# A token's decays loaded by four transfers, and key work moved one tile later, in a recurrent transformer layer

## The chip, the cores and the metric

The kernel runs on one core of a Trainium2 chip. A core has TensorE (PE, matrix products; PEld is its weight load), VectorE (DVE), ScalarE (ACT), GpSimd (POOL) and SyncE (SP, which here only issues DMA transfers), and 16 DMA engines that move data between the chip's memory (HBM) and the core's SBUF. The engines run independent instruction streams and wait for one another by semaphores. The metric is the device time of one execution in microseconds; 1083.39 us is the median of three runs before the change.

## The reference

Images become patch tokens, a recurrent cell runs over 38 tokens of each image, and an attention and a mixture-of-experts layer follow. The change touches the token front and the cell. Cut to these, the reference computes:

```python
h = layernorm(patches @ W + pos) * gamma + beta          # 32 images, 38 tokens, E = 256
x = layernorm(h)
xp = silu(x @ W_in.T)
k, v, q = (proj(xp, W) for W in (W_k, W_v, W_q))         # 8 heads of 32
beta = sigmoid(proj(xp, W_beta) + b_beta)                # the decays
S = zeros(32, 8, 32, 32)
for t in range(38):
    kn = k[t] / (norm(k[t]) + 1e-6)                      # normalised keys
    delta = v[t] - S @ kn
    S = tanh(beta[t] * S + outer(delta, kn))
    Sq = S @ q[t]
    out[t] = Sq * silu(Sq)
h = h + out @ W_out.T                                    # then attention and experts
```

## The kernel before

The work runs in stages; each ends with a barrier of all engines. Only the first two are touched.

**The front** (`front_stage`) takes the tokens in NT = 10 tiles of 128 rows: 4 tokens of 32 images, where rows are ordered by group of 8 images (n), token, image. Per tile PE multiplies the patches (`tokens`), turns the normalised rows (`turn`), forms the cell's input (`cell_input`), keys and queries (`keys_queries`) and values and decays (`values`). DVE adds positions and takes the statistics (`sums`, `tokens`); POOL raises the variance to the power -0.5 (`deviation`), since no square root is used, and likewise the norm of the keys (`norms`). The engines' loops over i are software pipelines: in round i an engine works on tile i for the token norm, on tile i-2 for keys and queries, on tile i-3 for values and decays. The order of calls in each loop is the order in which the engine runs them; nothing reorders them, and an instruction whose wait is open holds everything behind it on its engine.

In the loop before, DVE runs `keys(i-2)` as one piece: sum of the squares (L283), turned queries (L286), then, once POOL's `norms` are there, reciprocal (L288), scaled keys (L291), their turn (L295) and the spread into a block layout by group, `keys_by_group` (L298). ACT spreads the queries (L364). Decays go from DVE (bias, L309) to ACT (tanh of the half, L378) to POOL (0.5 x + 0.5, L431) and by DMA to HBM (`beta_rows`, L147). The values are split into three bf16 parts: ACT (`part0`, L374), DVE (`rest0`, L316), ACT (`part1`, L382), POOL (`part2`, L436), and go to `v_rows` (L149).

**The scan** (`scan_stage`) runs the 38 tokens one after another. State: two halves a = 0, 1 of 128 partitions x 1024, where partition 32 n + j is row j of group n, and the 1024 are 4 images x 8 heads x 32. Per token and half: POOL multiplies state and decays (L545), PE forms the state's product with the keys (L604) on top of minus the values (L599), DVE masks it to `delta` (L585), PE forms the outer product (L622), DVE subtracts it (L590), ACT takes the tanh (L552). One step later PE forms the outputs (L612), ACT copies them to `o_buf` (L565; before it writes, it waits until the store of two tokens ago has landed), and SP stores them to `o_full` (L505) and loads the wanted blocks back (L510).

The decays of a token are 32 rows of 256 numbers in HBM: 8 KB to a group. Each of the 32 partitions of a group needs all of its group's 8 KB, so a load reads each group's row 32 times: 128 rows of 8 KB, 1 MB a token. `load_beta` did this by one transfer whose source has the dimensions 4 groups, 32 copies (step 0), 2048 numbers. SP issues in the order: values and decays of token t+3 (once step t-1 has used their buffers), store of token t-2, wait for the store of token t-3, load of its blocks. Four buffers (AHEAD) hold values and decays. All transfers of SP stand in one queue. Tokens 0 and 1 are loaded in the front, tokens 2 and 3 at the scan's start behind twelve loads of later weights (L501).

Of the kernel before, what the change touches and what calls it, by code (L numbers as in the profile page):

```python
# [16 lines left out]
E = 256  # L17
# [6 lines left out]
NH_CELL, NCELL = 8, 32  # L24
B4 = P // NCELL
B8 = IMAGES // B4
# [8 lines left out]
NT = -(-TOKENS // P)  # L35
STEPS = P // IMAGES
LAST = T - STEPS * (NT - 1)
AHEAD = 4
# [28 lines left out]
def steps_in(m):  # L67

    return min(STEPS, T - STEPS * m)
# [16 lines left out]

def load_beta(sp, beta_rows, beta, t, s, beta_in):

    groups = beta_rows[t // STEPS, :, t % STEPS].rearrange("n (a b) e -> n a (b e)", a=1).broadcast_to([B4, NCELL, B8 * E])
    sp.dma_start(beta[s][:], groups).then_inc(beta_in[s], 16)  # L90


def front_stage(nc, d, ps, h_all, ident, later, kbd, qbd, v_rows, beta_rows, vrow, beta, S, o_all, zeroed, row_in,
# [10 lines left out]
    with Mem(nc, "front") as m:  # L104
# [144 lines left out]
        @block.vector  # L249
        def _(dve):  # L250
            def sums(i):
                s, k = i % 2, min(i, 1)
                dve.wait_ge(add_ready, i + 1)
                dve.wait_ge(xw_done, i + 1)
                dve.tensor_tensor(h_all[:, i], ps[:, XW + s, 0:E], add[:, i % RING], ALU.add).then_inc(h_ready, 1)
                dve.wait_ge(h_ready, i + 1)
                dve.bn_stats(stats[:, s, 0], h_all[:, i]).then_inc(st_ready, 1)
                dve.wait_ge(st_ready, 2 * i + 1)
                dve.bn_aggr(mv[:, s, 0], stats[:, s, 0]).then_inc(mv_ready, 1)
                dve.wait_ge(mv_ready, 2 * i + 1)  # L260
                dve.scalar_tensor_tensor(out=scaled[:, s], in0=h_all[:, i], scalar=mv[:, s, 0, 0:1], in1=gamma[:, k],
                                         op0=ALU.subtract, op1=ALU.mult).then_inc(g_ready, 1)

            def tokens(i):
                s, k = i % 2, min(i, 1)
                dve.wait_ge(g_ready, i + 1)
                dve.wait_ge(rs_ready, 2 * i + 1)
                dve.scalar_tensor_tensor(out=h_all[:, i], in0=scaled[:, s], scalar=rs[:, s, 0:1], in1=shift[:, k],
                                         op0=ALU.mult, op1=ALU.add).then_inc(h0_ready, 1)
                dve.wait_ge(h0_ready, i + 1)  # L270
                dve.bn_stats(stats[:, s, 1], h_all[:, i]).then_inc(st_ready, 1)
                dve.wait_ge(st_ready, 2 * i + 2)
                if i >= 2:
                    dve.wait_ge(z_ready, i - 1)
                dve.bn_aggr(mv[:, s, 1], stats[:, s, 1]).then_inc(mv_ready, 1)

            def by_token(t, s):
                return t[:, s].rearrange("q (x h) -> q h x", h=NH_CELL)

            def keys(i):  # L280
                s = i % 2
                dve.wait_ge(sq_ready, i + 1)
                dve.tensor_reduce(ss[:, s], sq[:, s].rearrange("p (h j) -> p h j", h=NH_CELL), AX.X, ALU.add).then_inc(ss_ready, 1)  # L283
                if i >= 2:
                    dve.wait_ge(q_out, i - 1)
                dve.transpose(by_token(qT, s), ps[:, KQ + s, E:]).then_inc(qt_ready, 1)  # L286
                dve.wait_ge(nrm_ready, i + 1)
                dve.reciprocal(kr[:, s, 1], kr[:, s, 0]).then_inc(rn_ready, 1)  # L288
                dve.wait_ge(rn_ready, i + 1)
                per_head = kr[:, s, 1].rearrange("p (h a) -> p h a", a=1).broadcast_to([P, NH_CELL, NCELL])  # L290
                dve.tensor_tensor(kn[:, s].rearrange("p (h j) -> p h j", h=NH_CELL),  # L291
                                  ps[:, KQ + s, 0:E].rearrange("p (h j) -> p h j", h=NH_CELL), per_head, ALU.mult
                                  ).then_inc(kn_ready, 1)
                dve.wait_ge(kn_ready, i + 1)
                dve.transpose(by_token(kT, s), kn[:, s]).then_inc(kt_ready, 1)  # L295
                dve.wait_ge(kt_ready, i + 1)
                rows = steps_in(i) * B8
                dve.tensor_tensor(kbd[:, STEPS * i:STEPS * i + steps_in(i)].rearrange("q s b n h -> q (s b) n h"),  # L298
                                  kT[:, s, 0:rows * NH_CELL].rearrange("q (x a h) -> q x a h", a=1, h=NH_CELL).broadcast_to(
                                      [P, rows, B4, NH_CELL]),  # L300
                                  own[:].rearrange("q (x n h) -> q x n h", x=1, h=1).broadcast_to([P, rows, B4, NH_CELL]),
                                  ALU.mult).then_inc(k_out, 1)

            def biased(i):
                s = i % V
                dve.wait_ge(vb_done, i + 1)
                if i >= V:
                    dve.wait_ge(b_out[s], 16 * (i // V))
                dve.tensor_tensor(vb[:, s], ps[:, VB + i % 2, E:], bb[:], ALU.add).then_inc(bx_ready, 1)  # L309

            def rest0(i):
                s = i % V
                dve.wait_ge(p0_ready, i + 1)
                if i >= V:
                    dve.wait_ge(p2_ready, i - V + 1)
                dve.tensor_tensor(rest[:, s], ps[:, VB + i % 2, 0:E], parts[:, s, 0], ALU.subtract).then_inc(r1_ready, 1)  # L316

            dve.wait_ge(tab_in, 48)
            for i in range(NT + 3):
                if i >= 3:  # L320
                    if i == 3:
                        dve.wait_ge(wp_in, 64)
                    biased(i - 3)
                if i < NT:
                    sums(i)
                if i >= 3:
                    rest0(i - 3)
                if i < NT:
                    tokens(i)
                if 2 <= i < NT + 2:  # L330
                    keys(i - 2)

        @block.scalar
        def _(act):
# [34 lines left out]
            def part0(i):  # L369
                s = i % V  # L370
                act.wait_ge(bx_ready, i + 1)
                if i >= V:
                    act.wait_ge(v_out[s], 16 * (i // V))
                act.activation(parts[:, s, 0], ps[:, VB + i % 2, 0:E], ACT.Copy).then_inc(p0_ready, 1)  # L374

            def decays(i):
                act.wait_ge(bx_ready, i + 1)
                act.activation(vb[:, i % V], vb[:, i % V], ACT.Tanh, scale=0.5).then_inc(bt_ready, 1)  # L378

            def part1(i):  # L380
                act.wait_ge(r1_ready, i + 1)
                act.activation(parts[:, i % V, 1], rest[:, i % V], ACT.Copy).then_inc(p1_ready, 1)  # L382

            for i in range(NT + 3):
                if 1 <= i < NT + 1:
                    copy_out(i - 1)
                if i >= 3:
                    part0(i - 3)
                    decays(i - 3)
                if 2 <= i < NT + 2:  # L390
                    squares(i - 2)
                if i >= 3:
                    part1(i - 3)
                if 1 <= i < NT + 1:
                    silu(i - 1)
                if i < NT:
                    normalised(i)
                if i == 2:
                    act.wait_ge(wp_in, 64)
                if 2 <= i < NT + 2:  # L400
                    queries(i - 2)

        @block.gpsimd
        def _(pool):
# [24 lines left out]
            def decays(i):  # L429
                pool.wait_ge(bt_ready, i + 1)  # L430
                pool.tensor_scalar(vb[:, i % V], vb[:, i % V], 0.5, 0.5, ALU.mult, ALU.add).then_inc(b_ready, 1)  # L431
# [12 lines left out]
            pool.wait_ge(power_ready, 2)  # L444
            added(0)
            for i in range(NT + 3):
                if i + 1 < NT:
                    added(i + 1)
                if i < NT:
                    deviation(i, 0)  # L450
                    deviation(i, 1)
                    offset(i)
                if i >= 3:
                    decays(i - 3)
                    part2(i - 3)
                if 2 <= i < NT + 2:
                    norms(i - 2)


def same_head(o_full, t):  # L460
# [6 lines left out]
def scan_stage(nc, d, ps, kbd, qbd, v_rows, beta_rows, o_full, o_all, vrow, beta, S, ident, const, const_in,  # L467
# [10 lines left out]
    with Mem(nc, "scan") as m:  # L478
# [59 lines left out]
        @block.gpsimd  # L538
        def _(pool):
            for t in range(T):  # L540
                pool.wait_ge(beta_in[t % AHEAD], 16 * (t // AHEAD + 1))
                for a in range(2):
                    if t >= 1:
                        pool.wait_ge(s_ready[a], t)
                    pool.tensor_tensor(Tb[a][:], beta[t % AHEAD][:, HALF * W * a:HALF * W * (a + 1)], S[a][:], ALU.mult  # L545
                                       ).then_inc(t_ready[a], 1)
# [1129 lines left out]
```

## Time and profile before

| | |
|---|---|
| timed, median of 3 runs | 1083.39 us (1083.36 to 1085.43) |
| the profiled execution | 1080.05 us, span 1078.3 us |
| front, 0 to about 126 us | PE 86.6 us busy in 125, clock 0.89 |
| scan, about 128 to 560 us | PE clock 0.70, DMA share 0.32 between 182 and 560 us |
| attention and others, 600 to 740 us | PE 116.8 us busy in 140 |
| experts, 740 to 1060 us | PE 246.0 us busy in 320 |

The span is the time from the first to the last instruction of the core; the execution's own time is a little longer. "Clock" is the share of TensorE's full speed that was granted, 1.0 being 2.4 GHz and 0.5 being 1.2 GHz; values between are means. "DMA share" is the mean busy share of the core's 16 DMA engines. Busy shares are means over stages with different limits, so what a change in a stage is worth is read from that stage's own rows.

### The profile page before, as it was taken

How to read it: one execution, taken by the hardware profiler on the slowest of the kernel's cores; microseconds unless marked ns; L12 is line 12 of the kernel's file. 1: busy time of each engine (PE TensorE's matmuls, PEld its weight loads, DVE VectorE, ACT ScalarE, POOL GpSimd, SP SyncE). 2: the span in 40 equal slices, each digit the busy share in tenths (PEclk: the TensorE clock that was granted, in tenths of full speed). 3: DMA queues.
4: the chain of work that ended last, by engine and by line, in shares of the span. 5: the costliest groups of instructions: out<-in, count | busy, mean ns of one | idle time of the engine just before them, and what ended most of it. 6: DMA issues, size and time to landing. Idle time of an engine off the chain costs nothing. (4 is left out here: it accounts for less than half of the span.)

```text
span 1078.3 us, 13389 instructions
## 1 busy us (share of the span) xinstructions
PE 713.6 (66%) x4580; PEld 431.5 (40%) x4581; DVE 361.1 (33%) x743; ACT 290.4 (27%) x593; POOL 351.7 (33%) x339
## 2 busy tenths in 40 slices
PE   6886553555565564655646968886506999999960
PEld 4553221122121221222224747775404666766640
DVE  2565421223222232232336246674510111111113
ACT  1433321222222222222246014452202222222210
POOL 3545433444344343443430266650060000000016
PEclk9988665667677666676777889999557999999995
DMA  7222323333333333333333000000971110000104
GB/s 247 77 78 78 99 102 120 127 123 121 129 121 128 122 121 128 122 127 124 129 92 104 1 11 2 0 0 29 428 291 33 36 31 29 29 29 29 34 25 136
DMA packets 56924, 102.24 MB, mean 95 GB/s; under 512 B 15888, under 2 KB 45360, under 8 KB 51888
## 3 DMA queue, kind: packets, MB, share of 16 engines
q1 hardware_dynamic: 54960, 96.42, 24.5%
q0 software_dynamic: 1920, 5.25, 1.5%
q8 instruction: 26, 0.43, 0.2%
q14 instruction: 18, 0.15, 0.0%
HBM read 77.39 MB, written 24.25 MB: 94 GB/s over the span
## 5 line engine op out<-in xcount | busy, mean ns | idle before, releaser
L545 POOL TENSOR_TENSOR new_state<-beta,state 128x1024 f32<-128x1024 f32 x76 | 178.8, 2355 | 249.7 <-ACT state L552 226.1
L612 PE MATMUL ps<-state,queries_by_group 128*32 128x256 f32 x608 | 74.1, 577 | 174.5 <-ACT o_buf L565 173.3
L590 DVE TENSOR_TENSOR new_state<-new_state,ps 128x1024 f32<-128x1024 f32 x76 | 92.8, 1221 | 285.9 <-PE ps L622 270.4
L552 ACT ACTIVATE state<-new_state 128x1024 f32<-128x1024 f32 x76 | 80.0, 1053 | 118.9 <-DVE new_state L590 118.9
L612 PEld LDWEIGHTS ps<-state,queries_by_group 128*32 128x32 f32 x608 | 21.7, 150 | 208.6 <-ACT o_buf L565 189.5
L1502 POOL DMA_INDIRECT y_rows<-y_slots,slot_hi x10 | 10.1, 1006 | 239.7 <-PEq L57 237.0
L622 PE MATMUL ps<-delta,keys_turned 32*128 32x256 f32 x608 | 80.1, 609 | 7.4 <-DVE delta L585 5.8
L1460 DVE TENSOR_TENSOR hidden<-ps,gate 128x352 f32<-128x352 f32 x52 | 27.3, 525 | 165.3 <-ACT gate L1444 165.3
L1404 PE MATMUL ps<-expert_wd,hiddenT 128*128 (+1 forms) x312 | 76.8, 388 | 1.0 <-ACT hiddenT L1437 1.0
L565 ACT ACTIVATE o_buf<-ps 128x512 f32<-128x512 f32 x38 | 22.6, 596 | 201.0 <-DMA o_full<-o_buf 200.3
L1391 PE MATMUL ps<-expert_wg,xT_tile 128*128 x208 | 71.5, 467 | 0.6 <-ACT xT_tile L1428 0.6
L1391 PE MATMUL ps<-expert_wu,xT_tile 128*128 x208 | 70.6, 462 | 0.0
L604 PE MATMUL ps<-state,keys_by_group 128*32 128x256 f32 x608 | 64.7, 508 | 0.0
L1404 PEld LDWEIGHTS ps<-expert_wd,hiddenT 128*128 128x128 f32 (+1 forms) x312 | 55.1, 189 | 15.5 <-issue 9.9
L622 PEld LDWEIGHTS ps<-delta,keys_turned 32*128 32x128 f32 x608 | 35.1, 270 | 63.3 <-issue 63.3
L964 POOL TENSOR_TENSOR k_masked<-k_rot,head_mask_t 128x304 f32<-128x304 f32 x64 | 50.8, 826 | 0.0
L1391 PEld LDWEIGHTS ps<-expert_wu,xT_tile 128*128 128x128 f32 x208 | 40.0, 192 | 22.6 <-issue 1.0
L1444 ACT ACTIVATE gate<-ps 128x352 f32<-128x352 f32 x52 | 24.1, 464 | 90.0 <-PE ps L1391 90.0
L1391 PEld LDWEIGHTS ps<-expert_wg,xT_tile 128*128 128x128 f32 x208 | 38.0, 193 | 18.0 <-issue 1.7
L585 DVE TENSOR_TENSOR delta<-ps,same_head 128x256 f32<-128x256 f32 x76 | 32.0, 421 | 23.4 <-PE ps L604 23.1
L1435 ACT ACTIVATE hiddenT<-ps 128x640 f32<-128x640 f32 x26 | 18.3, 704 | 79.0 <-PE ps L1382 79.0
L1369 PE MATMUL ps<-ident,x_tile 128*128 128x128 f32 x52 | 10.2, 279 | 38.6 <-DMA x_tile<-x_slots 38.6
(204 smaller groups left out, 1098.1 us busy)
## 6 DMA issues: line engine op xcount, KB each, us to landing
beta<-beta_rows SPq DMA_DIRECT2D x38, 1024.0 KB
o_full<-o_buf SPq DMA_DIRECT2D x38, 256.0 KB, 16.9
expert_wd<-in_wd SPq DMA_DIRECT2D x1, 6144.0 KB
expert_wg<-in_wg SPq DMA_DIRECT2D x8, 704.0 KB
expert_wu<-in_wu SPq DMA_DIRECT2D x8, 704.0 KB
tok_x<-in_xT SPq DMA_DIRECT2D x10, 384.0 KB, 5.0
x_slots<-empty_slot SPq DMA_DIRECT2D x1, 3328.0 KB, 11.8
x_tile<-x_slots SPq DMA_DIRECT2D x26, 128.0 KB, 2.1
```

The lines of the kernel that those rows point to most:

```text
L545: pool.tensor_tensor(Tb[a][:], beta[t % AHEAD][:, HALF * W * a:HALF * W * (a + 1)], S[a][:], ALU.mult).then_inc(t_ready[a], 1)
L552: act.activation(S[a][:], Tb[a][:], ACT.Tanh).then_inc(s_ready[a], 1)
L585: dve.tensor_tensor(blocks(D[a][:]), blocks(ps[:, R + a, 0:W]), mask[:].rearrange("q (h i) -> q h i", i=1).broadcast_to([P, NH_CELL, NCELL ...
L590: dve.tensor_tensor(tb, tb, ps[:, U:U + HALF, W * a:W * a + W], ALU.subtract).then_inc(a_ready[a], 1)
L604: mm = pe.matmul(ps[32 * b:32 * b + 32, R + a, 0:W], columns(kbd, t, HALF * a + b), S[a][:, W * b:W * b + W], start=False, stop=True)
L612: mm = pe.matmul(ps[32 * b:32 * b + 32, O, W * a:W * a + W], columns(qbd, t, HALF * a + b), S[a][:, W * b:W * b + W], start=True, stop=True)
L622: mm = pe.matmul(ps[:, U + b, W * a:W * a + W], kts[rows, t % 2, a, :], D[a][rows, :], start=True, stop=True)
L964: mul = pool.tensor_tensor(km[:, s, c, k], keys.broadcast_to([P, HG, T]), mask.broadcast_to([P, HG, T]), ALU.mult)
L1391: mm = pe.matmul(ps[:, bank + k, 0:HALF], xT[:, s, i * P:(i + 1) * P], w[:, ds(e, 1), i, k * HALF:(k + 1) * HALF].rearrange("q a n -> q (a ...
L1404: mm = pe.matmul(ps[:, Y, 0:E], hT[0:w, 1 - s, j, :], wd[0:w, ds(e, 1), j, :].rearrange("q a n -> q (a n)"), start=(j == 0), stop=(j == FULL))
L1444: act.activation(g[:, s, k * HALF:(k + 1) * HALF], ps[:, G + k, 0:HALF], ACT.Silu).then_inc(g_ready, 1)
L1460: dve.tensor_tensor(h[:, s, k * HALF:(k + 1) * HALF], ps[:, U + k, 0:HALF], g[:, s, k * HALF:(k + 1) * HALF], ALU.mult).then_inc(h_ready, 1)
```

## The change

The decays of a token are loaded by four transfers, one for each group, into that group's 32 partitions; POOL's wait counts four times 16. In the front `keys` is cut in three: `squares_queries` stays in the round of tile i-2, while reciprocal, scaled keys and their turn (`turned`) and the spread by group (`by_group`) move to the next round, with the values of the same tile; `rest0` stands behind `biased`; ACT and POOL put that tile's work at the start of their rounds, and POOL's third part stands between the two `deviation`s.

```diff
-    groups = beta_rows[t // STEPS, :, t % STEPS].rearrange("n (a b) e -> n a (b e)", a=1).broadcast_to([B4, NCELL, B8 * E])
-    sp.dma_start(beta[s][:], groups).then_inc(beta_in[s], 16)
+    for n in range(B4):
+        group = beta_rows[t // STEPS, n, t % STEPS].rearrange("(a b) e -> a (b e)", a=1).broadcast_to([NCELL, B8 * E])
+        sp.dma_start(beta[s][NCELL * n:NCELL * (n + 1), :], group).then_inc(beta_in[s], 16)
...
-            def keys(i):
+            def squares_queries(i):
...
                 dve.transpose(by_token(qT, s), ps[:, KQ + s, E:]).then_inc(qt_ready, 1)
+
+            def turned(i):
+                s = i % 2
                 dve.wait_ge(nrm_ready, i + 1)
...
                 dve.transpose(by_token(kT, s), kn[:, s]).then_inc(kt_ready, 1)
+
+            def by_group(i):
+                s = i % 2
                 dve.wait_ge(kt_ready, i + 1)
...
                     biased(i - 3)
+                    rest0(i - 3)
+                    turned(i - 3)
                 if i < NT:
                     sums(i)
                 if i >= 3:
-                    rest0(i - 3)
+                    by_group(i - 3)
                 if i < NT:
                     tokens(i)
                 if 2 <= i < NT + 2:
-                    keys(i - 2)
+                    squares_queries(i - 2)
...
             for i in range(NT + 3):
+                if i >= 3:
+                    if i == 3:
+                        act.wait_ge(wp_in, 64)
+                    part0(i - 3)
+                    decays(i - 3)
+                    queries(i - 3)
+                    part1(i - 3)
                 if 1 <= i < NT + 1:
                     copy_out(i - 1)
-                if i >= 3:
-                    part0(i - 3)
-                    decays(i - 3)
                 if 2 <= i < NT + 2:
                     squares(i - 2)
-                if i >= 3:
-                    part1(i - 3)
...
-                if i == 2:
-                    act.wait_ge(wp_in, 64)
-                if 2 <= i < NT + 2:
-                    queries(i - 2)
...
             for i in range(NT + 3):
+                if i >= 3:
+                    norms(i - 3)
+                    decays(i - 3)
                 if i + 1 < NT:
                     added(i + 1)
                 if i < NT:
                     deviation(i, 0)
+                if i >= 3:
+                    part2(i - 3)
+                if i < NT:
                     deviation(i, 1)
                     offset(i)
-                if i >= 3:
-                    decays(i - 3)
-                    part2(i - 3)
-                if 2 <= i < NT + 2:
-                    norms(i - 2)
...
-                pool.wait_ge(beta_in[t % AHEAD], 16 * (t // AHEAD + 1))
+                pool.wait_ge(beta_in[t % AHEAD], 16 * B4 * (t // AHEAD + 1))
```

On DVE, in the middle of the front, a round before runs like this, from a tile's sum of squares (`k_ss`) on; `keys_by_group` is the spread keys, `betas` the decays with their bias, `tok_scaled` the token rows on their way to being normalised:

```order
L283 TENSOR_REDUCE k_ss<-k_squares 128x8
L286 STREAM_TRANSPOSE q_turned<-ps 128x8x32
L288 RECIPROCAL k_norm<-k_norm 128x8
L291 TENSOR_TENSOR k_normed<-ps,k_norm 128x256
L295 STREAM_TRANSPOSE k_turned<-k_normed 128x8x32
L298 TENSOR_TENSOR keys_by_group<-k_turned,own_group 128x1024
L309 TENSOR_TENSOR betas<-ps,b_beta_t 128x256
L255 TENSOR_TENSOR h_all<-ps,tok_pos 128x256
L257 BN_STATS tok_stats<-h_all 128x6
L259 BN_AGGR tok_mv<-tok_stats 128x2
L261 SCALAR_TENSOR_TENSOR tok_scaled<-h_all,tok_mv,tok_gamma 128x256
L316 TENSOR_TENSOR v_rest<-ps,v_parts 128x256
```

and after the change, at the same place:

```order
L284 TENSOR_REDUCE k_ss<-k_squares 128x8
L287 STREAM_TRANSPOSE q_turned<-ps 128x8x32
L316 TENSOR_TENSOR betas<-ps,b_beta_t 128x256
L323 TENSOR_TENSOR v_rest<-ps,v_parts 128x256
L292 RECIPROCAL k_norm<-k_norm 128x8
L295 TENSOR_TENSOR k_normed<-ps,k_norm 128x256
L299 STREAM_TRANSPOSE k_turned<-k_normed 128x8x32
L256 TENSOR_TENSOR h_all<-ps,tok_pos 128x256
L258 BN_STATS tok_stats<-h_all 128x6
L260 BN_AGGR tok_mv<-tok_stats 128x2
L262 SCALAR_TENSOR_TENSOR tok_scaled<-h_all,tok_mv,tok_gamma 128x256
L305 TENSOR_TENSOR keys_by_group<-k_turned,own_group 128x1024
```

`betas` and `v_rest` have moved ahead of the reciprocal, and `keys_by_group` behind `tok_scaled`.

On POOL, one round of the front before, where `tok_rs` is the power of the variance and `k_root` that of the keys' squares:

```order
L413 TENSOR_SCALAR tok_ve<-tok_mv 128x1
L415 TENSOR_TENSOR tok_rs<-tok_ve,exponents 128x1
L413 TENSOR_SCALAR tok_ve<-tok_mv 128x1
L415 TENSOR_TENSOR tok_rs<-tok_ve,exponents 128x1
L420 TENSOR_SCALAR tok_nb<-tok_mv,tok_rs 128x1
L431 TENSOR_SCALAR betas<-betas 128x256
L436 TENSOR_TENSOR v_parts<-v_rest,v_parts 128x256
L425 TENSOR_TENSOR k_root<-k_ss,exponents 128x8
L427 TENSOR_SCALAR k_norm<-k_root 128x8
```

and after:

```order
L420 TENSOR_SCALAR tok_ve<-tok_mv 128x1
L422 TENSOR_TENSOR tok_rs<-tok_ve,exponents 128x1
L443 TENSOR_TENSOR v_parts<-v_rest,v_parts 128x256
L420 TENSOR_SCALAR tok_ve<-tok_mv 128x1
L422 TENSOR_TENSOR tok_rs<-tok_ve,exponents 128x1
L427 TENSOR_SCALAR tok_nb<-tok_mv,tok_rs 128x1
L432 TENSOR_TENSOR k_root<-k_ss,exponents 128x8
L434 TENSOR_SCALAR k_norm<-k_root 128x8
L438 TENSOR_SCALAR betas<-betas 128x256
```

The keys' power now follows `tok_nb` at once; the decays come behind it, and the third part of the values stands between the two powers of the tokens.

## Rows read from the trace of the kernel before

**Rows 1.** The busy time of two stages: the front and most of the scan.

```profile
core 0: us, PE busy (x) PEld busy (x) DVE busy (x) ACT busy (x) POOL busy (x), PEclk, DMA share, GB/s
0.00:125.00 125.00, 86.64 (x300) 55.68 (x301) 65.52 (x150) 43.89 (x112) 59.18 (x108) 0.89 0.33 109
...
182.00:560.00 378.00, 212.84 (x1772) 80.28 (x1772) 108.43 (x135) 99.52 (x138) 157.79 (x67) 0.70 0.32 122
```

**Rows 2.** Waits from 200 to 500 us: who waited for whom, us, times, longest.

```profile
ACT o_buf L565 <- DMA o_full<-o_buf: 155.2, 27, 6.7
```

**Rows 3.** Timeline of SP's queue in one step: start, duration, what.

```profile
307.30 3.21 SPq L90 DMA_DIRECT2D beta<-beta_rows  x1
...
317.42 0.33 SPq L510 DMA_DIRECT2D xh_all<-o_full  x1
...
318.58 4.43 SPq L90 DMA_DIRECT2D beta<-beta_rows  x1
```

**Rows 4.** Busy time of two short stretches, columns as in rows 1.

```profile
4.00:14.00 10.00, 7.38 (x22) 5.86 (x23) 1.52 (x4) 0.00 (x0) 1.97 (x3) 1.00 1.01 360
...
144.00:148.00 4.00, 0.00 (x0) 0.00 (x0) 0.00 (x0) 0.00 (x0) 0.00 (x0) 0.66 0.25 99
```

**Rows 5.** Timeline of DVE and POOL in the front, two tiles and the end.

```profile
77.59 0.42 DVE L309 TENSOR_TENSOR betas<-ps,b_beta_t 128x256 f32<-128x256 f32 x1
...
77.92 0.41 DVE L255 TENSOR_TENSOR h_all<-ps,tok_pos 128x256 f32<-128x256 f32 x1
...
78.83 0.18 DVE L259 BATCH_NORM_AGGREGATE tok_mv<-tok_stats 128x2 f32<-128x6 f32 x1
...
80.37 0.48 DVE L268 SCALAR_TENSOR_TENSOR h_all<-tok_scaled,tok_rs,tok_beta 128x256 f32<-128x256 f32 x1 [0.50 <-POOL tok_rs L415]
...
82.81 0.41 POOL L431 TENSOR_SCALAR betas<-betas 128x256 f32<-128x256 f32 x1
...
83.81 1.66 POOL L425 TENSOR_TENSOR k_root<-k_ss,exponents 128x8 f32<-128x8 f32 x1
...
85.85 0.20 DVE L288 RECIPROCAL k_norm<-k_norm 128x8 f32<-128x8 f32 x1 [3.46 <-POOL k_norm L427]
...
87.22 1.23 DVE L298 TENSOR_TENSOR keys_by_group<-k_turned,own_group 128x1024 f32<-128x1024 f32 x1
...
88.70 0.41 DVE L255 TENSOR_TENSOR h_all<-ps,tok_pos 128x256 f32<-128x256 f32 x1
...
109.90 0.42 DVE L309 TENSOR_TENSOR betas<-ps,b_beta_t 128x256 f32<-128x256 f32 x1
...
116.94 0.42 DVE L309 TENSOR_TENSOR betas<-ps,b_beta_t 128x256 f32<-128x256 f32 x1
```

**Rows 6.** DMA queue, 300 to 311.26 us: packets, MB, share of 16 engines.

```profile
q1 hardware_dynamic: 775, 1.38, 32.4%
```

**Rows 7.** Timeline of the scan's first tokens.

```profile
128.20 4.65 POOL L545 TENSOR_TENSOR new_state<-beta,state 128x1024 f32<-128x1024 f32 x2 [2.32 <-POOLq L57]
...
132.36 1.22 DVE L590 TENSOR_TENSOR new_state<-new_state,ps 128x1024 f32<-128x1024 f32 x1 [1.44 <-PE ps L622]
...
134.78 0.52 SPq L90 DMA_DIRECT2D beta<-beta_rows  x1
...
138.99 1.22 DVE L590 TENSOR_TENSOR new_state<-new_state,ps 128x1024 f32<-128x1024 f32 x1 [1.26 <-PE ps L622]
```

**Rows 8.** Timeline of the scan's last tokens.

```profile
549.65 1.22 DVE L590 TENSOR_TENSOR new_state<-new_state,ps 128x1024 f32<-128x1024 f32 x1 [0.87 <-PE ps L622]
...
554.51 1.22 DVE L590 TENSOR_TENSOR new_state<-new_state,ps 128x1024 f32<-128x1024 f32 x1 [0.88 <-PE ps L622]
...
557.58 0.60 ACT L565 ACTIVATE o_buf<-ps 128x512 f32<-128x512 f32 x1 [0.76 <-PE ps L612]
```

**Rows 9.** Busy time of four late microseconds, columns as in rows 1.

```profile
549.00:553.00 4.00, 3.50 (x49) 1.46 (x49) 2.48 (x3) 1.81 (x3) 3.33 (x2) 1.00 0.27 78
```

**Rows 10.** The tile `o_full`: its stores and loads, from issue to landing.

```profile
DMA to landing us min/median/max: 1.8/11.5/24.5
```

## The prediction, made before the result was known

> **What bounds the kernel now.** I read four views in this order. First, busy time by stage: the scan (182 to 560 us) holds a third of the span, PE is busy 213 of its 378 us, POOL 158, DVE 108, ACT 100, and the granted clock is 0.70 [rows 1]. So no engine is full there, and the engine shares alone do not say what the scan waits for. Second, the waits in the scan: the copy of the outputs, `o_buf<-ps` on ACT, waited 155 us in 27 times for the DMA `o_full<-o_buf` [rows 2]. That is a transfer with a small size (256 KB); the reader is to ask what it stands behind. Third, SP's own queue: one token's decays take 3.21 us to issue, SP then stands until an older store has landed (317.42), and the next token's decays are issued at 318.58, 11.28 us after these at 307.30 [rows 3]. A step takes 11.28 us. Fourth, the DMA share. From 144 to 148 us no compute engine works at all, one decays transfer is under way, and the share is 0.25 at 99 GB/s; in 4 to 14 us, where rows of 128 partitions are loaded, it is 1.01 at 360 GB/s [rows 4]. A share of 0.25 is 4 of 16 engines: the decays' source has a leading dimension of 4 groups, and each group's 32 copies go through one engine. At 99 GB/s the 1024 KB (1.049 MB) take 10.6 us. That nearly fills the 11.28 us step; the store, which shares those engines, comes last. So the scan is bound by four DMA engines, and twelve idle beside them.
>
> The front (0 to about 126 us) is bound by a loop through POOL and DVE: 10.78 us from one tile's `h_all` (77.92) to the next (88.70) [rows 5].
>
> **The change, part by part.** The sum is made against the profiled execution, 1080.05 us for a span of 1078.3. The median of the timed runs is 3.3 us higher, 1083.39.
>
> *Decays by four transfers.* Each now has 32 rows as its slowest dimension on both sides, like the many-row loads that ran at a share of 1.01. I take it that all 16 engines carry it. In one step of 11.26 us the queue kept 16 engines 32.4% busy [rows 6], which is 58.4 engine-us; the decays are 4 x 10.6 = 42.4 of them, the rest 16.0, or 1.0 us on each of 16. At one engine's 99/4 = 24.8 GB/s, sixteen move 1.049 MB in 2.65 us: 3.65 us of DMA per step, if nothing collides. If each transfer of 32 partitions gets half of that rate, 5.3 + 1.0 = 6.3 us. No row of before shows such a transfer, so both ends stay in the range.
>
> A page speaks for that upper end. The Trainium skill, "SBUF — State Buffer", section "Door 1: The DMA port swizzle", says that 32 neighbouring partitions reach 8 of 16 ports, about 218 GB/s, and that two transfers on disjoint partitions serialise. By it 1.049 MB would take an estimated 4.8 us and a step's DMA 5.8. No row here shows it.
>
> SP pays for three more issues. An issue with room in the queue took 0.52 us [rows 7]; four are 2.1 us, less than the 3.21 the one costs now while it waits for room. No gain or loss: SP's other work per step hides it.
>
> *What is late next.* With DMA out of the way the step is the compute chain. At full clock the subtractions `new_state<-new_state,ps` of the last tokens, when all decays had been loaded, go from 549.65 to 554.51 in two halves [rows 8]: 4.86 us per step. POOL's two multiplications take 4.65 of it [rows 7], so POOL, the chain DVE-PE-DVE, and state to state are within a few per cent of one another. At the low clock, in the first tokens, the same distance from 132.36 to 138.99 is 6.63 us per step [rows 7]. Which clock holds? In 549 to 553 us, with PE busy 3.50 of 4.0, the clock was 1.00, 2.4 GHz [rows 9]; the 0.70 of the scan comes with a wait of 5.7 us (155/27) in each step. I take the full clock and add 5% for loops that have no slack against each other: 5.1 us.
>
> Sum for the scan: now from the first multiplication, 128.20 [rows 7], to the end of the last output copy, 557.58 + 0.60 [rows 8], 430.0 us. After: 38 x 5.1 = 193.8; two first steps at the low clock, 2 x (6.63 - 4.86) = 3.5; the last subtraction to the end, 558.18 - 554.51 = 3.7; and a wait for the third token's decays. These are issued 6.6 us into the scan (134.78), behind twelve weight loads [rows 7]; four issues, 2.65 to 5.3 us of transfer and the shortest landing of this queue, 1.8 us [rows 10], give 13 to 16 us, and the second step ends at 13.3: 0 to 3 us, I take 2. Together 203.0, a gain of 227. The bounds: 4.86 per step gives 236, 6.3 gives 181, 6.63 gives 169.
>
> *The front.* The loop from `h_all` to `h_all` is now: POOL scales the decays and forms the third part (82.81 to 83.81, 1.00 us) before the norms; DVE adds the bias before `h_all` (77.59 to 77.92, 0.33); and from `BATCH_NORM_AGGREGATE` at 78.83 DVE waits for POOL's power until 80.37, 1.54 us, with little in between [rows 5]. In the new order the first two stand beside the chain, and the 1.2 us `keys_by_group`, which stood before `h_all` on the chain, fills the wait: it begins when the aggregate (0.18) and `tok_scaled` (0.48, as the like operation at 80.37) are through, 0.66 us on, and the power is ready when it ends. So 1.00 + 0.33 + (1.54 - 0.66) = 2.2 us per tile, 8.6 instead of 10.78. Seven tiles run in this loop: 15.5. The last three, without new tokens, take 7.04 each (109.90 to 116.94) [rows 5]. Their chain after the change is the norms (83.81 to 85.85, 2.04), `k_norm` to `keys_by_group` (85.85 to 87.22, 1.37), that product, 1.23, and a sum of squares, some 0.5: 5.2 us, 1.8 less each, 5.4. Front: 21 us. What is late next is PE: 86.6 us busy for ten tiles at clock 0.89 [rows 1] is 8.7 per tile, 7.7 at full clock. If the clock falls PE takes the loop, and the gain is 15 or less; no engine of the loop gets an instruction more, so I see no loss. Range 8 to 24.
>
> Total: 1080.05 - 227 - 21 = 832. The timed median may stand some 1 to 3 us above its profiled execution, as now; I forecast 833.
>
> **The rivals.**
> 1. *DMA stays the bound, at half rate.* For: nothing in the trace shows 16 engines writing 32 partitions. Against: loads run three tokens ahead, so only the mean rate counts. 38 x (6.3 - 5.1) = 46 more: 879. Chance 0.17.
> 2. *PE at the low clock in the scan.* For: the scan's matmuls are small and the clock stood at 0.70. Against: 1.00 in 549 to 553. 38 x (6.63 - 5.1) = 58 more: 891. Chance 0.07.
> 3. *The transfers do not spread:* each still rides on few engines. Then the scan stays and the front alone counts: 1059. Chance 0.05. For the spread stands the Trainium skill, "DMA: Bandwidth & Descriptors", section "Rules for kernel authors": the number of engines is set by the slowest dimension that is not 1, and a leading dimension under 16 confines a transfer to that many. The trace agrees for 4, with the share of 0.25; by this rule 32 rows use all 16, and the sum stands at 833.
> 4. *Slower: sixteen engines read the same 8 KB.* Now each row of decays feeds one engine, at 24.8 GB/s. In the new form one row feeds 16 at a time. If it can give only what two engines draw, 50 GB/s, a token's decays take 21 us, the scan gains 38 x (21 - 11.3) = 370, and the time is 1080 + 370 - 21, about 1430. It turns slower than before where a row gives less than 93 GB/s (1.049 MB in 11.28 us). Nothing shows such a limit. Chance 0.03.
>
> **How the numbers follow.** The forecast, a scan step of 4.86 to 5.6 us, has 0.68 and a range of its own of 816 to 853 (5.6 adds 19). To hold 8 in 10 the range takes in the half-rate case: 812 to 888. Left out are the most of the low clock, the cases 3 and 4, and a little below. About 0.2% (2 us) is what a measurement of this kernel can tell from no change. Faster: all but case 4 and a sliver, 0.95; same 0.02; slower 0.03.
>
> **What would show it.** Right: the DMA share in the scan well above 0.33, ACT's wait for `o_full<-o_buf` gone, multiplications on POOL nearly end to end, POOL busy over 90% of the scan, clock near 1.00 there, `h_all` 8.6 us apart. Half rate shows as a DMA share near 1 and POOL still waiting on ACT behind a store; the low clock as PE busy all through with granted clock 0.5; no spread as a share of 0.25 in a stretch with decays alone. The forecast is wrong if the scan's step is over 5.6 us or the front's loop over 9.5.

## The result: 881 us, inside the range but not by the mechanism held likeliest

The changed kernel takes 880.97 us (median of 4 runs, 875.79 to 896.84) against 1084.41 for the kernel before in the same series: a ratio of 0.810, 95% interval 0.806 to 0.814. A second series gave 880.37 us (872.96 to 895.04), ratio 0.807 (0.801 to 0.812). The rows below are those of the second series' profiled execution, 881.32 us with a span of 879.5, because the first series' profile was its longest run. Against the profiled execution before that is 198.7 us less, where 248 had been forecast (227 + 21).

Busy time by stage, the columns as in [rows 1]:

```profile
0.00:112.00 112.00, 82.63 (x300) 51.94 (x301) 66.78 (x150) 42.85 (x112) 65.61 (x109) 0.95 0.40 124
160.00:310.00 150.00, 113.93 (x1252) 46.18 (x1251) 75.20 (x96) 69.73 (x97) 113.74 (x49) 0.89 0.98 225
```

The scan's DMA share is 0.98 instead of 0.32, so all 16 engines carry the decays. But they move 225 GB/s, and no compute engine is full: PE 113.9 and POOL 113.7 of 150 us. The clock is 0.89 where 1.00 had been expected. The scan still waits for DMA, now for sixteen engines instead of four.

POOL's multiplications (count, min/median/max ns, first and last start) and ACT's output copies, in two views by line:

```profile
L553 POOL TENSOR_TENSOR new_state<-beta,state x76: 2337/2360/2378, 112.1 to 351.5; 128x1024 f32<-128x1024 f32 x76
```

```profile
L573 ACT ACTIVATE o_buf<-ps x38: 578/597/599, 125.7 to 357.5; 128x512 f32<-128x512 f32 x38
```

From the first half of token 0 to the second half of token 37 are 37.5 steps: (351.5 - 112.1) / 37.5 = 6.38 us per step. The first multiplication stands at 112.1 instead of 128.20 [rows 7], so the front gave 16.1 us. The scan runs from 112.1 to 358.1, 246.0 us instead of 430.0 [rows 7, 8]: it gave 184.0. 16.1 and 184.0 are 200.1; 1.4 us of that were lost again behind the scan.

The waits from 160 to 340 us (total, times, longest), the answer to [rows 2]:

```profile
POOL new_state L553 <- ACT state L560: 41.8, 48, 1.6
ACT o_buf L573 <- DMA o_full<-o_buf: 35.1, 28, 2.2
```

The wait for the store has shrunk from 5.7 us per step to 35.1/28 = 1.25, and is still there; POOL stands idle behind ACT, which stands behind the store. That is the pattern that the prediction had named for half rate.

SP's queue over two steps, the answer to [rows 3]:

```profile
222.83 1.81 SPq L91 DMA_DIRECT2D beta<-beta_rows  x4
...
229.25 2.97 SPq L91 DMA_DIRECT2D beta<-beta_rows  x4
```

Four issues take 1.81 us where the queue has room, 2.97 where it has not, 6.42 us apart: SP is not the bound.

The queue from 160 to 340 us (packets, MB, share of 16 engines), the answer to [rows 6]:

```profile
q1 hardware_dynamic: 24133, 40.35, 97.7%
```

40.35 MB in 180 us are 1.43 MB per step of 6.38 us, hardly more than the 1.38 MB of [rows 6]. The same bytes now take 6.38 x 0.98 = 6.25 us of all 16 engines per step; before they took 32.4% of 11.26, 3.65 us. So nearly the same bytes cost the engines 1.7 times as much time.

The DMA packets in the traces, each one piece that one engine moves, say which bytes. From 160 to 310 us a packet of 8 KB, which is one partition's decays of one token, took 311 ns in the median before and takes 605 now (mean 570). Added up over the packets of that stretch, the decays hold all 16 engines for about 4.7 us per step and everything else for 1.6.

One tile of the front on DVE and POOL, the answer to [rows 5]:

```profile
69.35 0.41 DVE L256 TENSOR_TENSOR h_all<-ps,tok_pos 128x256 f32<-128x256 f32 x1
...
70.47 0.48 DVE L262 SCALAR_TENSOR_TENSOR tok_scaled<-h_all,tok_mv,tok_gamma 128x256 f32<-128x256 f32 x1
70.52 0.51 POOL L420 TENSOR_SCALAR tok_ve<-tok_mv 128x1 f32<-128x1 f32 x1 [1.22 <-DVE tok_mv L260]
70.87 1.22 DVE L305 TENSOR_TENSOR keys_by_group<-k_turned,own_group 128x1024 f32<-128x1024 f32 x1
71.11 1.41 POOL L422 TENSOR_TENSOR tok_rs<-tok_ve,exponents 128x1 f32<-128x1 f32 x1
72.49 0.66 POOL L443 TENSOR_TENSOR v_parts<-v_rest,v_parts 128x256 bf16<-128x256 f32 x1
72.62 0.81 DVE L269 SCALAR_TENSOR_TENSOR h_all<-tok_scaled,tok_rs,tok_beta 128x256 f32<-128x256 f32 x1 [0.53 <-POOL tok_rs L422]
...
74.03 0.39 DVE L284 TENSOR_REDUCE k_ss<-k_squares 128x8 f32<-128x256 f32 x1
74.20 0.22 POOL L420 TENSOR_SCALAR tok_ve<-tok_mv 128x1 f32<-128x1 f32 x1 [1.05 <-DVE tok_mv L276]
...
74.50 0.57 POOL L422 TENSOR_TENSOR tok_rs<-tok_ve,exponents 128x1 f32<-128x1 f32 x1
...
78.62 0.40 DVE L256 TENSOR_TENSOR h_all<-ps,tok_pos 128x256 f32<-128x256 f32 x1
```

The power on POOL in the same place before:

```profile
79.69 0.57 POOL L415 TENSOR_TENSOR tok_rs<-tok_ve,exponents 128x1 f32<-128x1 f32 x1
```

A tile takes 78.62 - 69.35 = 9.27 us, not the forecast 8.6. The same power on 128x1 takes 0.57 us at 74.50 and 1.41 at 71.11, where DVE's `keys_by_group` runs beside it and ends at 72.09. Then DVE's L269 takes 0.81 us instead of 0.48, beside POOL's `part2` (72.49 to 73.15). Where the two engines were put side by side, one of the two instructions takes longer: POOL's power beside `keys_by_group`, which keeps its 1.22 us, and DVE's L269 beside `part2`, which keeps its 0.66. Both DVE instructions read two tensors from SBUF.

### The profile page after: what moved, and what is told of

Same layout as the page of the kernel before. It is cut to its first block and busy times, and to the rows that moved or that the text cites. A ratio compares the mean times of both kernels' runs of the same rounds, so it can differ in the third digit from the quotient of the medians.

```text
span 895.0 us, 13503 instructions
## 1 busy us (share of the span) xinstructions
PE 667.3 (75%) x4580; PEld 418.5 (47%) x4581; DVE 361.7 (40%) x743; ACT 290.3 (32%) x593; POOL 357.3 (40%) x339
## 5 line engine op out<-in xcount | busy, mean ns | idle before, releaser
L620 PE MATMUL ps<-state,queries_by_group 128*32 128x256 f32 x608 | 55.8, 444 | 49.4 <-ACT o_buf L573 48.1
L630 PE MATMUL ps<-delta,keys_turned 32*128 32x256 f32 x608 | 64.4, 496 | 14.4 <-DVE delta L593 13.4
L612 PE MATMUL ps<-state,keys_by_group 128*32 128x256 f32 x608 | 55.1, 439 | 0.0
L630 PEld LDWEIGHTS ps<-delta,keys_turned 32*128 32x128 f32 x608 | 28.9, 215 | 55.5 <-issue 55.5
L620 PEld LDWEIGHTS ps<-state,queries_by_group 128*32 128x32 f32 x608 | 18.0, 122 | 76.5 <-ACT o_buf L573 63.3
L573 ACT ACTIVATE o_buf<-ps 128x512 f32<-128x512 f32 x38 | 22.7, 596 | 55.4 <-DMA o_full<-o_buf 54.6
L1169 POOL DMA_INDIRECT x_slots<-xh_all,slot_hi x10 | 10.0, 1001 | 70.1 <-DVE slot_lo L1309 67.4
```

Of the source, the lines that this page charges most:

```text
L573: act.activation(obuf[:, t % 2].rearrange("q a m -> q (a m)"), ps[:, O, :], ACT.Copy).then_inc(o_out, 1)
L612: mm = pe.matmul(ps[32 * b:32 * b + 32, R + a, 0:W], columns(kbd, t, HALF * a + b), S[a][:, W * b:W * b + W], start=False, stop=True)
L620: mm = pe.matmul(ps[32 * b:32 * b + 32, O, W * a:W * a + W], columns(qbd, t, HALF * a + b), S[a][:, W * b:W * b + W], start=True, stop=True)
L630: mm = pe.matmul(ps[:, U + b, W * a:W * a + W], kts[rows, t % 2, a, :], D[a][rows, :], start=True, stop=True)
```

## The experiments

Step means (last less first start of POOL's multiplication, over 37.5) are of one profiled execution each; ratios are to the kernel before in the same series, with 95% intervals. The profiled executions lie within 5 us of their medians, except for the rows stored four times (873.02 us) and the stores on a queue of their own (850.93 us), whose steps are 0.2 to 0.3 us too long and too short if the whole difference lies in the scan.

| kernel | median us | ratio | step us |
|---|---|---|---|
| changed, again | 880.37 | 0.807 (0.801 to 0.812) | 6.38 |
| the load alone | 898.29 | 0.828 (0.824 to 0.832) | 6.32 |
| the front alone | 1069.70 | 0.987 (0.982 to 0.992) | 11.41 |
| own HBM row for each partition | 875.11 | 0.807 (0.804 to 0.809) | 6.26 |
| one transfer, 128 partitions | 841.86 | 0.776 (0.774 to 0.778) | 5.29 |
| rows stored four times | 862.71 | 0.795 (0.794 to 0.797) | 5.78 |
| order 0, 2, 1, 3 | 858.02 | 0.790 (0.786 to 0.793) | 5.84 |
| order 0, 2, 3, 1 | 875.90 | 0.806 (0.803 to 0.809) | 6.27 |
| two queues | 879.03 | 0.808 (0.804 to 0.811) | 6.14 |
| keys with one SBUF input | 875.87 | 0.807 (0.804 to 0.810) | |
| order 0, 2, 1, 3 and one-input keys | 854.29 | 0.786 (0.783 to 0.789) | 5.82 |
| the same, stores on a queue of their own | 858.14 | 0.792 (0.789 to 0.795) | 5.69 |

**The two halves of the change.** Changed kernel again, expected (its two theories are the read side and the write side, explained below):

> The changed kernel once more, beside the others of this group. Both theories: 876 to 882 us, as its undisturbed runs gave, a scan step of 6.4 to 6.7 us, DMA share in the scan 0.94 at 216 GB/s, h_all 9.3 us apart in the front.

The load alone (the first and the last hunk of the diff), expected:

> Only the decays' load is changed, the front's order is that of before. If the two parts do not act on each other: the scan gains what it gained, and the front takes its old time, 128.2 us to the first multiplication instead of 112.3, so 16 us above the changed kernel: 893 to 899 us. The rival, that the quicker front owes something to the quicker loads in it, gives less than 16 us between the two.

The front's new order alone (the other hunks), expected:

> Only the front's order is changed, the decays come by one transfer. If the parts do not act on each other: 1084 - 16 = 1068 us, the scan at 11.26 us per step. If the scan's gain needed the new front, it would be the same here, since nothing of the scan changes; if the front's loop of 9.3 us is held up by the four transfers of tokens 0 and 1, h_all stands closer than 9.3 us here.

Against 1086.24 us in their series, the load alone gives 188.0 us, the front alone 16.5, both together 205.9: they add to within 1.4 us, and the open question is the load's.

**Read side or write side?** In the load of the changed kernel 16 engines read one 8 KB row of HBM, and a transfer writes 32 partitions. Either could halve the rate.

```diff
-        group = beta_rows[...].broadcast_to([NCELL, B8 * E])
+        group = rows[NCELL * n:NCELL * (n + 1)]   # 32 different rows of the experts' third weights
```

> The decays are replaced by other numbers (rows of the experts' third weight), so the output is not the reference's; each of the 128 partitions gets a row of 8 KB of its own, still by four transfers of 32 partitions. Theory W (write side, 32 partitions): as the changed kernel, 876 to 882 us, DMA share 0.94. Theory R (one row read by 16 engines): the transfers run at the full rate, the step falls to 4.9 to 5.3 us, 825 to 845 us.

This kernel multiplies the state by other numbers than the decays; its time is read as that of the transfer. With an HBM row for each partition the time is that of the changed kernel, the same 0.807, and a packet of 8 KB takes 596 ns in the median. The theory of the one row that feeds 16 engines falls, and with it the fourth rival's mechanism.

Then the same numbers by one transfer into all 128 partitions:

```diff
-    for n in range(B4):
-        sp.dma_start(beta[s][NCELL * n:NCELL * (n + 1), :], ...)
+    sp.dma_start(beta[s][:], rows)   # 128 different rows, other numbers than the decays again
```

> As the one before, with the same other numbers in place of the decays, but by one transfer into all 128 partitions. Theory W: the full rate, 3.7 us of DMA per step, so the compute chain bounds the step at 4.9 to 5.3 us: 825 to 845 us, DMA share 0.6 to 0.8. Theory R, with rows of their own: the same. A time near 880 would say that neither is the bound, but the bytes or the compute chain.

841.86 us. By stage, columns as above, and POOL's multiplications by line:

```profile
160.00:310.00 150.00, 120.67 (x1481) 50.10 (x1481) 88.72 (x115) 82.83 (x116) 134.69 (x58) 1.00 0.81 251
```

```profile
L553 POOL TENSOR_TENSOR new_state<-beta,state x76: 2345/2366/2384, 112.8 to 311.0; 128x1024 f32<-128x1024 f32 x76
```

The share falls to 0.81 while more bytes move: 251/0.81 = 310 GB/s at a full share, against 225/0.98 = 230. POOL is busy 134.7 of 150 us, 90%, and the clock is 1.00. So the clock of 0.89 was a follower of the DMA, not a cause, and this is the state that the prediction had forecast: a step of 5.29 us. The rows read are those of the kernel with different rows in 32-partition transfers. What differs, and is worth 33 us, is how many partitions one transfer writes, and with it the number of transfers, one for four. A cost per transfer does not explain it: the 8 KB packets themselves take 309 ns in the median (mean 418) instead of 596 (mean 570).

**With the real decays.** Each group's row is stored four times in HBM, and one transfer of 16 rows x 8 copies fills 128 partitions:

```diff
-    for n in range(B4): ...
+    rows = beta_rows[t // STEPS, :, :, t % STEPS].rearrange("n c (a b) e -> (n c) a (b e)", a=1).broadcast_to([16, 8, B8 * E])
+    sp.dma_start(beta[s][:], rows)
-                sp.dma_start(beta_rows[i]..., vb[:, s])
+                for c in range(4):
+                    sp.dma_start(beta_rows[i, :, c]..., vb[:, s])
```

> The right decays: each group's row is stored four times in HBM, and one transfer with 16 rows as its leading dimension, each read eight times, fills all 128 partitions. Theory W: near the kernel with one transfer into 128 partitions, 830 to 850 us, if the 16 engines then write in 16 different places; if each engine takes 8 neighbouring partitions, engines four apart still meet, and it stays at 860 to 882. Theory R: 830 to 850, since each row has one reader. The front pays for three more stores per tile, 1 to 5 us.

862.71 us: a half-way result, and a packet of 8 KB takes 558 ns in the median. In the profiled execution the front ended 8 us later (first multiplication at 120.0) with four stores of decays for one, where 1 to 5 had been expected; without these 8 us it would still be some 13 above the 842 of the kernel before it. A transfer across 128 partitions is not enough by itself; what the 16 rows x 8 copies lack against 128 rows stays open.

**The order of the groups.** If the limit is on the write side and neighbouring groups share it, the order should count:

```diff
-    for n in range(B4):
+    for n in (0, 2, 1, 3):
```

> The four transfers in the order of groups 0, 2, 1, 3. Theory W (the write side: 32 neighbouring partitions take half of what 16 engines can write, and two engines share a way in): a pair of engines is apart once one lags the other by two packets, not by four, so more of the time runs at the full rate; a step between 5.0 and 6.4 us, 835 to 870 us. Theory R (the read side: 16 engines read one 8 KB row at once): the order changes nothing, 876 to 882 us.

858.02 us, 22 less for a permutation. To see whether any other order does it, or only one in which neighbours in the queue write different halves of the partitions, `(0, 2, 3, 1)`:

> The groups' transfers in the order 0, 2, 3, 1. In the order 0, 1, 2, 3 two of the four changes from one transfer to the next (1 to 2, 3 to the next token's 0) go from one half of the partitions to the other; in 0, 2, 1, 3 all four do; here again two (0 to 2, 3 to 1). If what pays is that neighbours in the queue write different halves, this runs like the changed kernel, 875 to 882 us. If the gain of the order 0, 2, 1, 3 came from something else (any order but the natural one), it runs at 858 us.

875.90 us, as the natural order. By stage, first 0, 2, 1, 3, then 0, 2, 3, 1:

```profile
160.00:310.00 150.00, 116.95 (x1368) 48.09 (x1368) 82.06 (x106) 76.91 (x106) 124.85 (x54) 0.95 0.98 247
```

```profile
160.00:310.00 150.00, 113.53 (x1284) 46.77 (x1280) 76.76 (x98) 70.72 (x99) 115.74 (x49) 0.92 0.96 229
```

At the same share near 1 the rate is 247 against 229 GB/s. Of the four changes from one transfer to the next (the one to the next token's first included) 0, 2, 3, 1 has two that go to the other half, as the natural order; 0, 2, 1, 3 has four. A packet of 8 KB takes 528 against 566 ns in the median. What this shows is that it costs time when two groups of the same half follow one another. That groups 0 and 1 (and 2 and 3) share a write limit which 0 and 2 do not share is the reading that fits; it is argued, not shown, for the order of the reads in HBM changes with the groups, and how the engines overlap at a change of half is not seen in the trace.

**Both halves at once, on two queues.** Groups 0 and 1 from SP, 2 and 3 from ACT:

```diff
-                load_beta(sp, beta_rows, beta, t, t % AHEAD, beta_in)
+                load_beta(sp, beta_rows, beta, t, t % AHEAD, beta_in, (0, 1) if t >= AHEAD else range(B4))
...
                 tanh(1, t)      # ACT's loop
+                if 1 <= t and t + AHEAD - 1 < T:
...
+                    load_beta(act, ..., t + AHEAD - 1, (t + AHEAD - 1) % AHEAD, beta_in, (2, 3))
```

> Groups 0 and 1 are issued by SP, groups 2 and 3 by ACT behind its second tanh, so that transfers into both halves of the partitions are under way at once all the time. Theory W (the write side of a 32-partition transfer limits it, and partitions 0 to 63 and 64 to 127 do not share that limit): the scan gains at least as much as by the order 0, 2, 1, 3, up to the 842 us of the transfer into 128 partitions: 842 to 858 us, less what two issues of some 0.5 us per step on ACT cost where they delay a tanh (up to 38 x 1.0). If the engines work each queue off in turn without overlap, nothing changes: 880 us.

879.03 us: a miss. By stage:

```profile
160.00:310.00 150.00, 116.04 (x1312) 47.01 (x1304) 78.95 (x102) 73.50 (x101) 119.43 (x51) 0.91 0.97 234
```

234 GB/s, 4% over the changed kernel's 225, in an execution of 874.54 us; the medians show no gain in time. With a DMA share of 0.97 it is still the transfers that bound it, not ACT's two issues. The theory of the write side had promised more. What is left of it is that the partitions of a transfer set the rate, by the two kernels with different rows; that two transfers under way would use both halves falls. The Trainium skill, "SBUF — State Buffer", section "Can I just issue two DMAs to hit both halves?", says just this: transfers into the two halves run on the same engines, and two at once brought 6%. Here it is 4%, and 10% (225 to 247) by the order of one queue.

**The front.** One SBUF input instead of two for DVE's `keys_by_group`:

```diff
-                dve.tensor_tensor(kbd[...], kT[...].broadcast_to(...), own[...].broadcast_to(...), ALU.mult).then_inc(k_out, 1)
+                for n in range(B4):
+                    cp = dve.tensor_scalar(kbd[:, ..., n]..., kT[...], own[:, n:n + 1], None, ALU.mult)
+                cp.then_inc(k_out, 1)
```

> In the front the spread by group is done by four operations with a per-partition factor, which read one SBUF tensor each instead of two. Theory S (DVE with two SBUF inputs and POOL hold each other up: the power on POOL took 1.40 instead of 0.57 us beside it): the power falls back to 0.57 us, and the loop from 9.3 to 8.5 to 8.8 us; 5 us less in all, 871 to 876. Rival (the longer power has another cause, or four operations cost as much as they save): 9.2 us or more, 876 to 884.

One tile on DVE and POOL:

```profile
67.59 0.41 DVE L256 TENSOR_TENSOR h_all<-ps,tok_pos 128x256 f32<-128x256 f32 x1
...
69.11 1.60 DVE L306 TENSOR_SCALAR keys_by_group<-k_turned,own_group 128x256 f32<-128x256 f32 x4
69.35 0.67 POOL L422 TENSOR_TENSOR tok_rs<-tok_ve,exponents 128x1 f32<-128x1 f32 x1
...
70.63 0.47 DVE L269 SCALAR_TENSOR_TENSOR h_all<-tok_scaled,tok_rs,tok_beta 128x256 f32<-128x256 f32 x1
...
76.30 0.41 DVE L256 TENSOR_TENSOR h_all<-ps,tok_pos 128x256 f32<-128x256 f32 x1
```

DVE's product costs 1.60 us in four pieces instead of 1.22 in one, yet the tile takes 8.71 us instead of 9.27: POOL's power is down to 0.67 and L269 to 0.47. The scan began at 108.3 instead of 112.1. The kernel with both changes, next, has the same in its trace: 8.70, 0.67 and 0.47 us, and 108.0. The test changes two things at once, the inputs and the length of a piece. For the inputs speaks a short instruction in the tile of the changed kernel above: POOL's `tok_ve` takes 0.51 us beside `tok_scaled` (0.48 us, two SBUF inputs) and 0.22 beside `k_ss` (0.39 us, one). The median, 875.87, is 4.5 us lower, but the ratio to the kernel before is the same 0.807: the trace shows the gain, the times alone do not.

**The best of it.** Order and keys together:

> The order of the groups 0, 2, 1, 3 and keys_by_group with one SBUF input, in one kernel. If the two effects are separate, the front gives its 0.56 us per tile (the loop 8.71 us instead of 9.27; the first multiplication of the scan was 3.8 us earlier in the trace) on top of 858.0: 853 to 856 us. If the scan only waits longer for its first decays, the gain is lost: 858.

854.29 us, in the 853 to 856 that the two effects added give, though the interval of its ratio overlaps that of the order alone. It beats the kernel before by 21.4% and the changed one by 0.786/0.807, 2.6%. Last, the same with the outputs' stores issued by ACT, to see whether the store's place behind the decays is the wait:

```diff
-                if t >= 2:
-                    store(t - 2)      # SP
...
                 tanh(1, t)
+                if t >= 1:
+                    store(t - 1)      # ACT
```

> The kernel with the order 0, 2, 1, 3 and the one-input keys_by_group, with each output's store issued by ACT on a queue of its own instead of by SP behind the decays' loads. In the kernel with that order ACT waited 27.4 us in 28 times for the store between 160 and 340 us, at a DMA share of 0.91. If the wait is the store's place behind the loads in one queue, it goes, and the step falls toward the 5.34 us of the transfer into 128 partitions: up to 38 x 0.5 = 19 us, 836 to 850. If the wait only shows that the DMA engines as a whole are late (the loads then come later by as much as the store comes earlier), no change: 852 to 857.

858.14 us, no faster. The waits from 160 to 310 us, first of its parent, then of this kernel:

```profile
ACT o_buf L573 <- DMA o_full<-o_buf: 20.9, 24, 2.5
```

```profile
DVE new_state L597 <- POOL new_state L545: 29.0, 18, 2.7
POOL new_state L545 <- DMA beta<-beta_rows: 22.7, 23, 2.0
ACT o_buf L565 <- DMA o_full<-o_buf: 10.4, 16, 1.3
```

ACT's wait for the store went from 20.9 us to 10.4, and POOL, which had no wait for the decays there, now waits 22.7 us for them, at a DMA share of 1.00. The place of the store behind the loads had shown the wait, not caused it: the engines as a whole are late.

## Why the prediction was right in range and wrong in mechanism

- **Bound by four engines:** right. The load alone gives 188 us, and the wait on the store was its sign.
- **The spread to all 16:** right, a share of 0.98 against 0.32. The third rival is out.
- **The DMA's size, 3.65 us per step: the step that failed.** The prediction took the rate of an engine among four, 24.8 GB/s, for sixteen, and so 2.65 us for the decays and 1.0 for the rest. Measured are 6.25 us of 16 engines per step, about 4.7 for the decays and 1.6 for the rest; the upper end had been 6.3. Between the two it chose the lower one, though no row showed a 32-partition transfer, and gave the other 0.17. Its argument against that rival, that loads run three tokens ahead, holds against late loads, not against a mean rate below what the step wants. So the scan stayed bound by DMA, with a step of 6.38, over the 5.6 that the prediction had named as its sign of being wrong. The range held because it had been widened to take in the half-rate case. The Trainium skill's rule that it had weighed there, "SBUF — State Buffer", section "Door 1: The DMA port swizzle", 32 partitions on half of the ports, gave 218 GB/s and an estimated 5.8 us. The trace agrees to about 5% for the decays: packets of 8 KB with a mean of 570 ns on 16 engines are 230 GB/s. The rest takes 0.6 us more than the 1.0 of that sum. What the prediction adds there, that two transfers serialise, stands in the section on two DMAs, cited above.
- **The first rival's sum:** 879 us, measured 881. It had -181 for the scan (measured -184.0) and -21 for the front (measured -16.1). That it came so near is luck in part: its 5.3 us for the decays were 0.6 too much and its 1.0 us for the rest 0.6 too little.
- **The compute step, 5.1 us:** 5.29 once the DMA is out of the way, within the 4.86 to 5.6 of the forecast, with a granted clock of 1.00. The second rival, the low clock, is out. Had the decays come at the rate of one transfer into 128 partitions, the time would have been 842, in the forecast's own 816 to 853.
- **SP:** four issues cost 1.81 us, 2.1 forecast, hidden as said.
- **The wait for the first loads:** 2 us forecast. POOL's idle time behind decays is 6.0 us in 3 times in the whole scan, all of it by 140 us. The third token's wait is 3.08, the upper end of the forecast's 0 to 3; the two after it, 1.40 and 1.56, had not been counted.
- **The front, 2.2 us per tile:** 1.5 measured (10.78 to 9.27). The mechanism was right and a term was missing: filling the wait for POOL's power with DVE's product makes that power 0.84 us longer, and `part2` beside L269 costs another 0.33. The product with one SBUF input takes both away and reaches 8.71, near the 8.6. PE, named as next, was not the bound at a clock of 0.95: from 40 to 100 us DVE's waits in the loop are for POOL and ACT.
- **Sixteen engines on one 8 KB row:** no cost seen, by the kernel with a row for each partition.

Of the 49 us by which the gain fell short, 43 are the scan's (246.0 us instead of 203.0): 38 steps of 6.38, the first waits included, are 242, where 193.8 + 3.5 + 2 had been forecast. The front's are 5, and 1 lies behind the scan.

## What to carry to other kernels

When a transfer is spread over more engines, work out its time with the rate that the engines show into that many partitions, and where no row shows one, give the half rate as much weight as the full. A wait on a small store behind large loads can mean that the engines are late as a whole. Here it did, at a DMA share near 1: another queue for the store moved the wait, and only transfers that held the engines for less time shortened the step. When two instructions are put side by side to fill a wait, look whether they are on DVE with two SBUF inputs and on POOL; that fill was not free here.

## What the runs showed that was not expected

- The order of the four transfers of 256 KB, with nothing else changed, is worth 22 us (880.37 to 858.02); of the three orders run it is the only one in which every change of transfer goes to the other half of the partitions (0, 2, 3, 1: 875.90).
- One transfer of 16 rows x 8 copies into 128 partitions took 558 ns per packet of 8 KB and 862.71 us in all, one of 128 rows 309 ns and 841.86 us.
- Beside DVE's `keys_by_group` (1.22 us, two SBUF inputs) POOL's power on 128x1 took 1.41 us instead of 0.57; beside four one-input products (1.60 us together) 0.67.
